# Mixture of experts: 25 pieces of 512 tokens with stationary weights, the rest in tiles of 128

**Profiler page.** How to read it: one execution, slowest core, us unless ns; L and a number is a source line. 1 busy time by engine, 2 the same in 40 slices (tenths; PEclk the granted TensorE clock), 3 DMA queues, 4 the chain that set the end, 5 groups by cost and what they waited for, 6 DMA issues and landing times. The chain is left out here.

```text
span 1648.3 us, 43468 instructions
## 1 busy us (share of the span) xinstructions
PE 1501.8 (91%) x11448; PEld 1223.0 (74%) x11448; DVE 902.7 (55%) x4033; ACT 1020.2 (62%) x3463; POOL 1020.1 (62%) x1662
## 2 busy tenths in 40 slices
PE   6999999999999999999999999989379999999960
PEld 4777877777787777777777787777268888888850
DVE  4666657566565656656575665756323333333327
ACT  6866666666666666656666665666046666666646
POOL 7856465665647566564756656565366666666644
PEclk9999999999999999999999999999589999999985
DMA  7100000000000000000000000000022232111126
GB/s 227 27 12 11 10 10 13 17 10 10 11 10 10 16 14 10 10 11 10 13 17 10 10 10 11 10 14 5 4 42 50 49 103 95 48 48 48 48 94 236
DMA packets 67620, 58.38 MB, mean 35 GB/s; under 512 B 30736, under 2 KB 56464, under 8 KB 67472
## 3 DMA queue, kind: packets, MB, share of 16 engines
q1 hardware_dynamic: 53136, 33.79, 7.4%
q0 software_dynamic: 13184, 18.85, 4.2%
q10 hardware_dynamic: 1152, 4.19, 0.6%
HBM read 38.49 MB, written 18.30 MB: 34 GB/s over the span
## 5 line engine op out<-in xcount | busy, mean ns | idle before, releaser
L387 POOL TENSOR_TENSOR p_sb<-p_sb,rinv 128x256 f32<-128x256 f32 (+1 forms) x1024 | 485.3, 505 | 388.3 <-DVE rinv L547 387.7
L588 DVE CUSTOM_DVE_ANT_0 psS<-psS,mask 128x256 f32<-128x256 f32 (+1 forms) x1024 | 336.4, 389 | 293.0 <-issue 221.0
L497 ACT ACTIVATE p_sb<-psS,nmax 128x256 f32<-128x256 f32 (+1 forms) x1024 | 421.5, 424 | 1.8 <-DVE nmax L588 1.8
L448 ACT ACTIVATE qk_sb<-psT 128x512 f32<-128x512 f32 x256 | 152.8, 597 | 276.5 <-PE psT L722 276.5
L554 DVE COPY pT_sb<-psPT 128x384 f32<-128x384 f32 x512 | 276.6, 545 | 23.1 <-PE psPT L745 23.1
L745 PE MATMUL psPT<-ident,p_sb 128*128 128x128 f32 x1536 | 239.8, 290 | 25.9 <-POOL p_sb L387 24.6
L734 PE MATMUL psS<-qk_sb 64*128 64x256 f32 (+1 forms) x2048 | 237.2, 349 | 5.6 <-ACT qk_sb L448 2.4
L734 PEld LDWEIGHTS psS<-qk_sb 64*128 64x128 f32 x2048 | 180.6, 186 | 78.3 <-ACT p_sb L497 36.9
L766 PE MATMUL psYZ<-pT_sb,v_sb 128*64 128x256 f32 (+1 forms) x2048 | 228.2, 344 | 0.5 <-ACT yT_sb L469 0.5
L497 ACT ACTIVATION_READ_ACCUMULATOR p_sb<-psS,nmax 128x1 f32 x1024 | 217.3, 212 | 0.0
L745 PEld LDWEIGHTS psPT<-ident,p_sb 128*128 128x128 f32 x1536 | 166.8, 143 | 68.0 <-POOL p_sb L387 30.1
(11 more groups left out here) (141 smaller groups left out, 2675.0 us busy)
## 6 DMA issues: line engine op xcount, KB each, us to landing
xT_raw<-in_xT SPq DMA_DIRECT2D x32, 128.0 KB, 2.1
x_res<-in_x SPq DMA_DIRECT2D x32, 128.0 KB, 2.2
w_raw<-in_w SPq DMA_DIRECT2D x16, 256.0 KB, 5.8
x<-x_cur SPq DMA_DIRECT2D x32, 128.0 KB, 1.9
x_all<-x SPq DMA_DIRECT2D x4, 1024.0 KB, 9.7
ya<-y SPq DMA_DIRECT2D x8, 512.0 KB, 4.4
yb<-y SPq DMA_DIRECT2D x8, 512.0 KB, 5.6
out<-o ACTq DMA_DIRECT2D x8, 512.0 KB, 3.1
```

The source lines that it names most:

```text
L387: last = nc.gpsimd.tensor_tensor(p[:, h, o:o + w], p[:, h, o:o + w], rinv[j][:, h, c:c + 1].to_broadcast([P, w]), ALU.mult)
L448: nc.scalar.activation(qk_sb[at.par(off)][:], T[:], ACT.Copy).then_inc(qk_ready, 1)
L497: nc.scalar.activation(p_sb[at.par(-1, PB)][:, h * PH + o:h * PH + o + w], S[j][:, h * BANK + o:h * BANK + o + w], ACT.Exp, bias=nmax[j][: ...
L588: nc.vector.tensor_tensor_reduce(out=s_ap, in0=s_ap, in1=mask[:, 2 * P - w:], scale=1.0, scalar=3.0e38, op0=ALU.add, op1=ALU.min, accum_ou ...
```

**Timings so far.**

- median of 3 runs: 1654.8 us (1652.0 to 1654.94)
- profiled execution, its own time: 1650.06 us
- its span: 1648.3 us
- granted TensorE clock, mean: 0.957
- TensorE busy in the span: 1501.8 us (91%)
- first row transpose of the experts: at 1203.4 us
- 1300 to 1500 us: TensorE, VectorE, ScalarE, GpSimd busy: 200.0, 69.1, 121.8, 137.3 us
- last stage, from the last scatter's landing: about 1598 to 1648 us

**Reference program.**

```python
logits = x_flat @ Wg
probs = softmax(logits)
top_w, top_idx = top_k(probs, 2)
top_w = top_w / sum(top_w)
h1 = x @ W1[e]            # 128 -> 512
h3 = x @ W3[e]            # 128 -> 512
hidden = silu(h1) * h3
expert_out = hidden @ W2[e]   # 512 -> 128
out = sum over the two experts of top_w * expert_out
x = layernorm(x + out)
```

**Patch.** Two ways to treat a tile.

The table lists 25 pieces of 512 rows and then 35 tiles of 128. For a piece the first layer has 128 columns of the expert's weights stationary and 512 tokens moving, so the hidden tile comes out with its 512 features in the partitions and is multiplied straight from VectorE's product into the second layer, with no transposes. The weights of the piece's expert (1 MB, four matrices) are copied by DMA from SBUF to one of two fixed buffers in SBUF. Row gathers run four pieces ahead of the scatters, with one wait for each piece; VectorE weighs the results in place of ScalarE. Single tiles are treated as before. The buffers of the last stage are fewer, with sums in place.

```diff
+            link(nc.vector.tensor_scalar(capped[:], running(quads)[:], float(QUADS), None, ALU.min))
+            nc.vector.memset(taken[:, E:E + 1], 0.0)
+            nc.vector.tensor_copy(taken[:, 0:1], capped[:, 0:1])
+            link(nc.vector.tensor_tensor(taken[:, 1:E], capped[:, 1:E], capped[:, 0:E - 1], ALU.subtract))
+            link(nc.vector.scalar_tensor_tensor(out=rest[:], in0=taken[:, 0:E], scalar=-float(QUAD // P), in1=tiles[:],
+                                                op0=ALU.mult, op1=ALU.add))
...
 def experts_phase(nc, ctx, keep, x1, slot_list, y, x1_all, out):
 
+    up_all = keep["up"]
     w1_hi, w3_hi = keep["w_hi"]
     w1_lo, w3_lo = keep["w_lo"]
     w2 = keep["w2"]
@@ -860,13 +893,19 @@
     N = x1.shape[0] * x1.shape[1]
     D = x1.shape[2]
     A = F // P
+    G = QUAD // P
     REGION = N
-    TILES = table.shape[2]
-    SR = 8
-    XR = 16
-    HR = 4
-    YR = 8
-    LAG = 10
+    QUADS = 2 * N // QUAD - (E - 1)
+    FIRST = G * QUADS
+    SINGLES = table.shape[2] - QUADS
+    TILES = FIRST + SINGLES
+    assert A == G and QUADS % 2 == 1
+    XR = 20
+    SR = 4
+    YR = 12
+    TR = 3
+    LEAD = 4
+    AHEAD = 8
 
...
     entry = sb("slots", [P, TILES, 3], U32)
+    w_now = [sb(f"w_now{i}", [P, 4, F], F32R) for i in range(2)]
     xg = [sb(f"xg{i}", [P, D]) for i in range(XR)]
-    xg_hi = [sb(f"xg_hi{i}", [P, P], F32R) for i in range(HR)]
-    xg_lo = [sb(f"xg_lo{i}", [P, P], F32R) for i in range(HR)]
+    xg_hi = [sb(f"xg_hi{i}", [P, QUAD], F32R) for i in range(2)]
+    xg_lo = [sb(f"xg_lo{i}", [P, QUAD], F32R) for i in range(2)]
     gate = [sb(f"gate{i}", [P, F]) for i in range(2)]
     hid = [sb(f"hid{i}", [P, F]) for i in range(2)]
-    hidT_sb = [sb(f"hidT_sb{i}", [P, F]) for i in range(2)]
-    y_sb = [sb(f"y_sb{i}", [P, D]) for i in range(YR)]
+    hidT_sb = [sb(f"hidT_sb{i}", [P, F]) for i in range(TR)]
+    y_sb = sb("y_sb", [P, YR, D])
     H1 = [ps(f"psH1{i}") for i in range(2)]
     H3 = [ps(f"psH3{i}") for i in range(2)]
-    XT, HT, YO = ps("psXT"), ps("psHT"), ps("psYO")
+    XT, HT = ps("psXT"), ps("psHT")
+    YO = [ps(f"psYO{i}") for i in range(2)]
 
...
+    def tiles_of(n):
+
+        return range(G * n, G * n + G) if n < QUADS else range(FIRST + n - QUADS, FIRST + n - QUADS + 1)
+
+    def unit_of(t):
+
+        return t // G if t < FIRST else QUADS + t - FIRST
+
...
+        def load_weights(q):
+            e = sp.value_load(table[0:1, 1, q:q + 1], min_val=0, max_val=E - 1)
+            wait(sp, up_done, A * (q - 1))
+            sp.dma_start(w_now[q % 2][:].bitcast(F32), up_all[:, bass.ds(e, 1)].rearrange("p e m f -> p (e m) f").bitcast(F32)
+                         ).then_inc(w_landed[q % 2], 16)
+
+        def load_slots(n):
+            tiles = tiles_of(n)
+            wait(sp, slots_landed[n % SR], n // SR * 16)
+            row = sp.value_load(table[0:1, 0, n:n + 1], min_val=0, max_val=E * (REGION + P) - P if n >= QUADS else E * REGION - QUAD)
+            sp.dma_start(entry[:, tiles.start:tiles.stop], slot_list[bass.ds(row, len(tiles) * P)].rearrange("(a p) w -> p a w", p=P)
+                         ).then_inc(slots_landed[n % SR], 16)
+
+        load_slots(0)
+        load_weights(0)
+        load_slots(1)
+        load_weights(1)
+        for n in range(2, AHEAD):
+            load_slots(n)
...
+        parts = [slice(n * runs // 4, (n + 1) * runs // 4) for n in range(4)]
+        for q in range(2, QUADS):
+            load_weights(q)
+            for n in range(AHEAD + 3 * (q - 2), min(AHEAD + 3 * (q - 1), QUADS + SINGLES)):
+                load_slots(n)
+            if q % 4 == 0 and parts:
+                part = parts.pop(0)
+                sp.dma_start(x1_all[:, part.start * TOKENS:part.stop * TOKENS].rearrange("p (n t) d -> p n t d", t=TOKENS),
+                             x1_runs[:, part]).then_inc(x1_landed, 16)
+        assert not parts and AHEAD + 3 * (QUADS - 2) >= QUADS + SINGLES
         sp.wait_ge(x1_landed, 16 * 4)
...
+            if n >= RA:
+                sp.wait_ge(sum2, n - RA + 1)
+            sp.dma_start(ya[n % RA][:], rows(y, n)).then_inc(a_landed[n % RA], 16)
+            if n >= RB:
+                sp.wait_ge(o_ready, n - RB + 1)
+            sp.dma_start(yb[n % RB][:], rows(y[N:2 * N], n)).then_inc(b_landed[n % RB], 16)
 
...
         def gather(t):
-            pool.wait_ge(slots_landed[t % SR], t // SR * 16 + 16)
-            wait(pool, xT_done, t - XR + 1)
             nc.gpsimd.indirect_dma_start(out=xg[t % XR][:], out_offset=None, in_=x1.rearrange("b c d -> (b c) d"),
                                          in_offset=bass.IndirectOffsetOnAxis(ap=entry[:, t, 0:1], axis=0)
                                          ).then_inc(x_gathered[t % XR], 16)
 
+        def gather_unit(n):
+            pool.wait_ge(slots_landed[n % SR], n // SR * 16 + 16)
+            wait(pool, xT_done, tiles_of(n).stop - XR)
+            for t in tiles_of(n):
+                gather(t)
+
         def scatter(t):
-            pool.wait_ge(y_ready, t + 1)
             nc.gpsimd.indirect_dma_start(out=y, out_offset=bass.IndirectOffsetOnAxis(ap=entry[:, t, 1:2], axis=0),
-                                         in_=y_sb[t % YR][:], in_offset=None).then_inc(y_stored[t % YR], 16)
-
-        for t in range(TILES + LAG):
-            if t >= LAG:
-                scatter(t - LAG)
-            if t < TILES:
-                gather(t)
+                                         in_=y_sb[:, t % YR], in_offset=None).then_inc(y_stored[t % YR], 16)
+
+        def scatter_unit(n):
+            pool.wait_ge(y_ready, tiles_of(n).stop)
+            for t in tiles_of(n):
+                scatter(t)
+
+        def beside(q):
+
+            n = q + LEAD
+            return range(n, n + 1) if n < QUADS else range(QUADS + G * (n - QUADS), QUADS + G * (n - QUADS) + G)
+
+        for n in range(LEAD):
+            gather_unit(n)
+        for q in range(QUADS):
+            for n in beside(q):
+                gather_unit(n)
+            scatter_unit(q)
+        for k in range(SINGLES):
+            if k + LEAD * G < SINGLES:
+                gather_unit(QUADS + k + LEAD * G)
+            scatter_unit(QUADS + k)
 
         def first_sum(n):
-            r = n % R
-            pool.wait_ge(landed[r], n // R * 32 + 32)
-            if n >= R:
-                pool.wait_ge(sum2, n - R + 1)
-            nc.gpsimd.tensor_tensor(s1[r][:], x1_all[:, n * TB:(n + 1) * TB], ya[r][:], ALU.add).then_inc(sum1, 1)
+            pool.wait_ge(a_landed[n % RA], n // RA * 16 + 16)
+            a = ya[n % RA]
+            nc.gpsimd.tensor_tensor(a[:], x1_all[:, n * TB:(n + 1) * TB], a[:], ALU.add).then_inc(sum1, 1)
 
...
-        def x_high(t):
+        def quad_high(q):
+            act.wait_ge(xT_done, G * q + G)
+            wait(act, up_done, A * (q - 1))
+            nc.scalar.activation(xg_hi[q % 2][:], XT[:], ACT.Copy).then_inc(xT_hi_done, G)
+
...
         act.wait_ge(consts, 1)
         nc.scalar.activation(one_silu[:], one[:], ACT.Silu).then_inc(silu_loaded, 1)
-        x_high(0)
-        for t in range(TILES + 2):
+        quad_high(0)
+        for u in range(FIRST):
+            silu(u)
+            if u % A == 1 and u // A + 1 < QUADS:
+                quad_high(u // A + 1)
...
+        def quad_low(q):
+            dve.wait_ge(xT_hi_done, G * q + G)
+            nc.vector.tensor_tensor(xg_lo[q % 2][:], XT[:], xg_hi[q % 2][:].bitcast(F32), ALU.subtract).then_inc(xT_split, G)
+
...
+        def quad_hidden(u):
+            dve.wait_ge(gate_done, u + 1)
+            wait(dve, down_done, u - TR + 1)
+            nc.vector.tensor_tensor(hidT_sb[u % TR][:], H3[u % 2][:], gate[u % 2][:], ALU.mult).then_inc(hid_ready, 1)
+
...
+        def weigh(n, bank, done):
+            tiles = tiles_of(n)
+            dve.wait_ge(down_done, done)
+            for t in tiles:
+                wait(dve, y_stored[t % YR], t // YR * 16)
+            w = entry[:, tiles.start:tiles.stop, 2:3].bitcast(F32).to_broadcast([P, len(tiles), D])
+            r = tiles.start % YR
+            nc.vector.tensor_tensor(y_sb[:, r:r + len(tiles)], bank[:, 0:len(tiles) * D].rearrange("p (a d) -> p a d", d=D), w,
+                                    ALU.mult).then_inc(y_ready, len(tiles))
+
+        quad_low(0)
+        for u in range(FIRST):
+            quad_hidden(u)
+            if u % A == 1:
+                if u // A + 1 < QUADS:
+                    quad_low(u // A + 1)
+                if u >= A:
+                    weigh(u // A - 1, YO[(u // A - 1) % 2], u // A * A)
...
+        def expert(n):
+            return pe.value_load(table[0:1, 1, n:n + 1], min_val=0, max_val=E - 1)
+
+        def quad_transpose(q):
+            wait(pe, xT_split, G * q)
+            for a in range(G):
+                t = G * q + a
+                pe.wait_ge(x_gathered[t % XR], t // XR * 16 + 16)
+                last = nc.tensor.transpose(XT[:, a * P:a * P + P], xg[t % XR][:], ident[:])
```

(241 more changed lines are left out.)

50 lines of the change are left out of this document (14 added, 36 removed).

**Predicted.** Only TensorE time was taken to count in the expert stage. The terms -35 - 2.8 + 4 + 2 gave -32 us, or -42 by the other term; the likeliest case between was 1619 us, range 1606 to 1638 us.

**Outcome.** Run time went down by 2.6%.

The changed kernel takes 1612.15 us (median of 4 runs, 1610.54 to 1616.45); the kernel before took 1653.89 us in the runs beside it. The ratio is 0.9742, 95% interval 0.9724 to 0.976: 41.7 us less.

The account below looks back on a forecast made before the run.

Parts of the forecast that it names:

- The mis-sized term: Expert stage, pieces: four transposes per tile go, a piece needs 9.9 us instead of 11.3, 35 us less over 25 pieces.
- upper term: Expert stage, pieces: if 0.10 us a tile behind the transposes goes as well, the saving is up to 45 us.
- One tile fewer: Expert stage: 135 tiles, one fewer than before, 2.8 us less.
- The start: First piece: four gathers needed before its first multiplication, three more at 1.26 us each, about 4 us added.
- The seam between pieces and single tiles: Expert stage: the change from pieces to single tiles drains the pipeline once, about 2 us added.
- The weight copy: Pieces: 1 MB hides within about 10.8 us; if it takes 14.1, about 1673 us; slower by over 0.2%: 0.07.
- GpSimd's lag: Pieces: eight indirect transfers take 10.1 us against 9.9; gathers four pieces ahead and three pieces of output buffers absorb it.

**Why the prediction was right in the main, and where its sum was off.**

The forecast was 1619 us (1606 to 1638), 36 us less than before; measured were 1612.15 us, 41.7 us less.

**The main cause.** TensorE was the bound of the expert stage before (busy for 200.0 us of the 200 from 1300 to 1500 us), and the change takes work from it, as forecast: with the weights stationary the first layer delivers the hidden tile with features in the partitions, which the second layer needs, and four transposes per tile go. A piece of four tiles takes 9.57 us in place of 11.33, and 25 x 1.76 = 44 us are the gain. Shown by undoing this alone: with pieces, weight copies, early gathers and everything else kept but the tokens stationary again, the kernel took 1657.0 us beside 1657.3 us for the kernel before (ratio 0.9998, interval 0.9986 to 1.0011), and its expert stage was 43.6 us longer than the change's. The swap itself costs nothing: the six first-layer multiplications of a tile take 1.47 us this way and 1.48 us the other. The Trainium skill, "TensorE: Matmul & The Clock Gate", section "What a matmul computes", says that the stationary operand enters the product transposed. By that, exchanging the two operands gives the transposed product.

**The mis-sized term.** The forecast put 35 us on the transposes by their own length (0.35 us a tile), and up to 45 with 0.10 us a tile for the hand-over, the time lost when TensorE passes from them to the next kind of multiplication, and took a value between. Measured were 44 us. The second layer's eight multiplications take 0.81 us in the pieces, where first-layer multiplications follow, and 0.89 us where the transposes follow, in the kernel before and in the one with the swap undone. So a tile saves 0.35 + 0.08 us, and not 0.35. The forecast had looked for the hand-over behind the transposes, in the first two of the six first-layer multiplications; those still take as long as before (1.47 us for the six). That its upper term came so near was luck: the time lost lay ahead of the transposes and happened to be of the same size.

**One tile fewer.** 135 tiles for 136, 2.8 us, as forecast: with the 44 us it makes 46.8 of the 47.2 us by which the expert stage is shorter, from its first first-layer multiplication to the issue of its last scatter.

**The start**, from the table's first step to the first first-layer multiplication, was put 4 us longer and was 6.0 longer. The forecast counted the issue of three more gathers, and the trace has 3.8 us for that (1206.15 to 1209.94). Not counted were three things. The first gather starts 0.5 us later behind the table's first step. The split of 512 columns into high and low part takes 0.7 us longer than that of 128 (0.60 and 0.69 us against 0.28 and 0.29). And the rows land late: the second gather's landed 5.3 us behind its start, while two weight copies of 1 MB ran, against 2.6 us for the first gather before; by subtraction that is worth about 1 us. That the copies cause the late landing was argued from their place in time only; it was not tried apart. The seam between pieces and single tiles, put at 2 us, shows one wait of 0.8 us.

**The last stage** was not in the sum at all, and is 2.8 us longer. It has the same work, but two output buffers for three, and sums made in place in the buffers that y is loaded into, so a load has to wait for a normalisation and a normalisation for a store. The chain that ended last in the changed kernel goes through both:

```profile
1580.87 3.09 ACT o L1152 x8
1583.98 6.38 DMA out<-o
1590.45 3.19 ACT o L1152 x8
1593.66 6.53 DMA yb<-y
1600.28 1.24 DVE yb L1219
```

The stage took 54.9 us for 52.1, and 54.2 to 54.9 in five traces with these buffers. With the output buffers turned into two more sum buffers both waits left the trace and the stage took 50.5 us. The time of that whole kernel does not show the gain: it took 0.9746 of the kernel before, the change 0.9742.

**The weight copy**, the strongest way to a slower kernel, was rightly judged as hidden: it takes some 5 us. The forecast gave it 10.8; by the rows it has about 10, since a copy taken up at 1349.33 is needed one period of 9.57 us behind 1349.85, where the piece before it starts. Leaving out 23 of the 25 copies left the kernel at 0.9738 of the kernel before on the same chip, against 0.9742 with them. In the trace six first-layer multiplications take 1.48 us while the DMA share is at 0.9 to 1.0 (1352.13 to 1353.61), as they do just ahead of that copy (1347.56 to 1349.04). The Trainium skill, "Trainium Architecture — The Big Picture", section "What this means for kernel authors", says that the engines' side and the DMA side of SBUF do not contend; the traces agree, with 185 GB/s with the copies and 74 GB/s without them at the same TensorE work in 100 us. The Trainium skill, "DMA: Bandwidth & Descriptors", section "Where 436 GB/s comes from", puts the limit of a copy within SBUF at 435 GB/s; the trace agrees, with 426 GB/s of all transfers at the height of a copy.

**GpSimd's lag** was seen but put too small: 10.1 us against 9.9 a piece, where the traces have 10.15 against 9.57, or 14.5 us over 25 pieces. It was absorbed all the same, by the lead that the forecast named, and less lead does not do it: with gathers three pieces ahead in place of four the kernel took 1622.7 us beside 1657.3 us for the kernel before on that chip (ratio 0.9798), and with two 1742.8 us, slower than before the change.

**What stays open:** the measured terms, -44, -2.8, +6.0 and +2.8 us, add up to -38 us; the two traces differ by 38.4 us from the table on, and the medians by 41.7. No run shows where the other 3 us lie. There is one trace of each kernel, and the time ahead of the table, where the attention has the same code, scatters by 6.5 us among the traces of six kernels with pieces.

**What to carry to other kernels.**

Where a saturated TensorE transposes the result of one multiplication for the next, ask whether exchanging stationary and moving operand delivers it transposed; count the time from start to start, since the saving holds the hand-over as well as the transposes. When the bound engine gets faster, reckon the next one's pace a piece at the new period: here GpSimd became the slower one, and the gain was kept only by a lead long enough to last until the pieces end. A change that takes its SBUF from another stage can have a price there, here 2.8 us, which belongs in the sum.

**What the runs showed of the hardware that was not expected.**

One wait for four indirect transfers does not make their issue cheaper. The gap of 0.30 us ahead of each is there in the middle of a batch, as it was ahead of a gather with waits of its own in the kernel before, and the transfers have the same length (0.94 to 1.00 us). Eight transfers of 128 rows take GpSimd 10.15 us; four gathers and four scatters of the kernel before (0.96 and 0.98 us) with such gaps would add up to 10.2.

When TensorE has to wait for rows its clock falls too. With gathers two pieces ahead it waited three times for 0.9 to 1.0 us in one period. The windows view shows the granted clock (the last but two of the numbers) at 1.00 while it worked, at 0.96 in the 3 us in which it began to wait, and then at 0.50, the lower of its two levels (1.2 GHz), first with a wait and then when it worked again:

```profile
1402.00:1406.00 4.00, 4.00 (x28) 3.55 (x27) 1.25 (x2) 1.19 (x2) 3.09 (x4) 1.00 0.16 49
...
1409.00:1412.00 3.00, 1.10 (x5) 0.41 (x3) 0.69 (x1) 0.60 (x1) 1.90 (x3) 0.96 0.33 75
1412.00:1414.00 2.00, 1.05 (x4) 0.79 (x5) 0.00 (x0) 0.17 (x1) 0.00 (x0) 0.50 0.11 33
1414.00:1417.00 3.00, 3.00 (x12) 2.61 (x12) 1.38 (x2) 0.43 (x1) 0.44 (x1) 0.50 0.03 8
```

At that level eight second-layer multiplications took 1.60 us (1413.54 to 1415.14), where they take 0.81 us at the other.
